# Last attention of a four-layer network: independent row minima, and one probability unit in four turned by a transposing transfer

### What is the reference?

```python
q = jnp.transpose(q * scale, (0, 2, 1, 3))
k = jnp.transpose(k, (0, 2, 1, 3))
v = jnp.transpose(v, (0, 2, 1, 3))
q = _fq_sym(q, axis=-1)          # rounded to 127 steps of the row's largest
k = _fq_sym(k, axis=-1)
v = _fq_sym(v, axis=2)
attn = jnp.einsum('bhqd,bhkd->bhqk', q, k)
attn = jax.nn.softmax(attn.astype(jnp.float32), axis=-1)
attn = _fq_unsigned(attn, axis=-1)   # s = max(attn) / 255; round(attn / s) * s
out = jnp.einsum('bhqk,bhkd->bhqd', attn, v)
```

### What does the change do?

In `attend3` both halves of a head take their own minimum of the negated, scaled scores (with the negative step alone); GpSimd takes the smaller one and adds the constant in one instruction, and the exponential has scale -1. The second half no longer waits for the first half's result. VectorE makes no copies any more. The odd unit of every second head (not among the first 16 units nor the last 4) is transposed by a transfer from SBUF to SBUF on the SP queue, straight into the room that the product with the values reads; the other units take TensorE and ScalarE as before. There are eight rooms each for counts and transposed counts, and the product runs six units behind. The row scaling and the stores move back accordingly. In the stage before, one small VectorE instruction a tile goes, since only one step is kept. Two orders move elsewhere: in `gqa` the rotation tables are made later on VectorE, before the first use; in `xatt2` GpSimd's addition of the output bias (`keep`) waits for the normalised rows and stands one place earlier.

```diff
@@ gqa, VectorE
-            for m, name in enumerate(("qn", "kn")):
...
-            last.then_inc(s["tables"], 1)
-            dve.wait_ge(s["tables"], 1)
+            def tables():
+                for m, name in enumerate(("qn", "kn")):
...
+                last.then_inc(s["tables"], 1)
@@ rope(t)
+                if t == 0:
+                    dve.wait_ge(s["tables"], 1)
@@ loop over i
                 at(scale, i + 3)
+                if i == -2:
+                    tables()
                 at(rope, i + 2)
@@ xatt2, GpSimd
             def keep(t):
+                pool.wait_ge(s["normed"], t + 1)
                 x_ready(pool, t)
...
                 at(squares, i + 3)
+                at(keep, i + 5)
                 at(rstd, i + 6)
-                at(keep, i + 6)
@@ qkv3, VectorE
-                nc.vector.tensor_scalar(steps[:, 0, t], step[:, 0:NH], HD ** -0.5, None, ALU.mult).then_inc(s["q_step"], 1)
-                nc.vector.tensor_scalar(steps[:, 1, t], step[:, 0:NH], HD ** -0.5, -1.0, ALU.mult, ALU.mult).then_inc(s["n_step"], 1)
+                nc.vector.tensor_scalar(steps[:, t], step[:, 0:NH], HD ** -0.5, -1.0, ALU.mult, ALU.mult).then_inc(s["n_step"], 1)
@@ attend3
-    KR, TR, DR = 8, 3, 16
+    KR, TR, ER = 8, 3, 8
+    LAG = 6
+    EVERY = 2
...
-        ex = sb("ex", [P, 4, UK], U16)
-        pw = sb("pw", [P, 4, UK // 2])
+        ex = sb("ex", [P, ER, UK], U16)
+        pw = sb("pw", [P, ER, UK // 2])
...
-        def on_dve(u):
-            return u % DR == DR - 1
+        def by_dma(u):
+            return u % 2 == 1 and u // 2 % EVERY == EVERY - 1 and 2 * ER <= u < NU - 4
+
+        turned_ahead = [sum(not by_dma(v) for v in range(u)) for u in range(NU)]
+        landed_ahead = [sum(by_dma(v) for v in range(u % ER, u, ER)) for u in range(NU)]
+
+        def counts_read(eng, u):
+            eng.wait_ge(s[f"landed{u // 2 % 4}"], (landed_ahead[u] + 1) * 16) if by_dma(u) else eng.wait_ge(s["turned"], turned_ahead[u] + 1)
+
+        def turned_kept(eng, u):
+            eng.wait_ge(s[f"landed{u // 2 % 4}"], (landed_ahead[u] + 1) * 16) if by_dma(u) else eng.wait_ge(s["evacuated"], turned_ahead[u] + 1)
@@ SP
+            def turn(u):
+                sp.wait_ge(s["exped"], u + 1)
+                if u >= ER:
+                    sp.wait_ge(s["attended"], u - ER + 1)
+                sp.dma_start_transpose(out=pT[u % ER], in_=ex[:, u % ER].bitcast(F16)).then_inc(s[f"landed{u // 2 % 4}"], 16)
...
-            for t in range(B):
-                if t + 2 < B:
-                    load(t + 2)
-                store(t)
+            for u in range(NU + LAG + 10):
+                t, at = u // UN, u % UN
+                if u < NU and by_dma(u):
+                    turn(u)
+                if at == UN - 1 and t + 2 < B:
+                    load(t + 2)
+                if t and at == LAG + 9:
+                    store(t - 1)
...
@@ GpSimd
-                nc.gpsimd.tensor_scalar(mx[:, t % 2, h, 2:3], mx[:, t % 2, h, 1:2], -1.0, LN255, ALU.mult, ALU.add).then_inc(s["bias"], 1)
+                nc.gpsimd.tensor_scalar(mx[:, t % 2, h, 2:3], mx[:, t % 2, h, 0:1], mx[:, t % 2, h, 1:2], LN255, ALU.min, ALU.add).then_inc(s["bias"], 1)
@@ ScalarE
-                if n >= 2:
-                    act.wait_ge(s["turned"], u - 2)
-                nc.scalar.activation(ex[:, u % 4:u % 4 + 2], kept[:, u % KR:u % KR + 2], ACT.Exp, bias=mx[:, t % 2, h, 2:3],
+                if u >= ER:
+                    counts_read(act, u - ER)
+                    counts_read(act, u - ER + 1)
+                nc.scalar.activation(ex[:, u % ER:u % ER + 2], kept[:, u % KR:u % KR + 2], ACT.Exp, bias=mx[:, t % 2, h, 2:3], scale=-1.0,
                                      accum_out=sums[:, t % 2, h:h + 1]).then_inc(s["exped"], 2)
...
-                    if u >= 0 and not on_dve(u):
+                    if u >= 0 and not by_dma(u):
                         evacuate(u)
@@ VectorE
                 dve.wait_ge(s["scores"], u + 1)
-                if half:
-                    dve.wait_ge(s["kept"], u)
                 if u >= KR:
                     dve.wait_ge(s["exped"], u - KR + 1)
-                nc.vector.tensor_tensor_reduce(kept[:, u % KR], S[:, u % 2], zero[:].to_broadcast([P, UK]), steps[:, 0, t, h:h + 1], best[:, 0:1] if half else -3.0e38,
-                                               ALU.add, ALU.max, best[:, half:half + 1]).then_inc(s["kept"], 1)
-            def evacuate(u):
-                dve.wait_ge(s["turned"], u + 1)
-                nc.vector.tensor_copy(pw[:, u % 4], TPW[:, u % TR]).then_inc(s["by_dve"], 1)
+                nc.vector.tensor_tensor_reduce(kept[:, u % KR], S[:, u % 2], zero[:].to_broadcast([P, UK]), steps[:, t, h:h + 1], 3.0e38,
+                                               ALU.add, ALU.min, best[:, half:half + 1]).then_inc(s["kept"], 1)
...
-                    if at == 4:
+                    if at == LAG + 2:
                         row_steps(t - 1)
-                    if at == 6:
+                    if at == LAG + 4:
                         scale_rows(t - 1)
-                    if at == 7:
+                    if at == LAG + 5:
                         scale_columns(t - 1)
@@ TensorE
             def turn(u):
+                rank = turned_ahead[u]
                 pe.wait_ge(s["exped"], u + 1)
-                if u >= TR:
-                    evacuated(pe, u - TR)
+                if rank >= TR:
+                    pe.wait_ge(s["evacuated"], rank - TR + 1)
...
-                evacuated(pe, u)
+                turned_kept(pe, u)
...
-            for u in range(NU + 2):
-                if u < NU:
+            for u in range(NU + LAG):
+                if u < NU and not by_dma(u):
                     turn(u)
                 if u + 5 < NU:
                     score(u + 5)
-                if u >= 2:
-                    attend(u - 2)
+                if u >= LAG:
+                    attend(u - LAG)
```

More of the change, by code:

```diff
@@ L875, in _ @@
             cos, sin = w("cos"), w("sin")
-            for m, name in enumerate(("qn", "kn")):
[L877 to L881, removed]
-            last.then_inc(s["tables"], 1)
-            dve.wait_ge(s["tables"], 1)
+            def tables():
+                for m, name in enumerate(("qn", "kn")):
+                    wn = w(name)
+                    nc.vector.tensor_tensor(rot[:, 2 * m, 0:half], cos, wn[:, 0:half], ALU.mult)
+                    nc.vector.tensor_tensor(rot[:, 2 * m, half:], cos, wn[:, half:], ALU.mult)
+                    nc.vector.scalar_tensor_tensor(rot[:, 2 * m + 1, 0:half], sin, -1.0, wn[:, half:], ALU.mult, ALU.mult)
+                    last = nc.vector.tensor_tensor(rot[:, 2 * m + 1, half:], sin, wn[:, 0:half], ALU.mult)
+                last.then_inc(s["tables"], 1)
             def stats(t):
@@ L2288, in qkv3 @@
             e_loaded0 e_loaded1 e_loaded2 e_loaded3 q_stored0 q_stored1 stats mean var rstd normed xT_psum xT qk_psum qk amax step_max recip
-            divided rounded q_step n_step q_placed kq k_hi k_r1 k_mid k_r2 k_lo v_psum v v_part v_range v_all v_scale v_recip v_divided v_done
+            divided rounded n_step q_placed kq k_hi k_r1 k_mid k_r2 k_lo v_psum v v_part v_range v_all v_scale v_recip v_divided v_done
             qT_psum qT kT_psum kT""")
@@ L2612, in attend3 @@
             weights_next q_loaded0 q_loaded1 o_stored0 o_stored1
-            zeroed scores kept bias exped turned by_act by_dve
+            zeroed scores kept bias exped turned evacuated landed0 landed1 landed2 landed3
             attended row_recip probs_step scaled o_done""")
         S = k["psum"][:, 0:4, :].rearrange("p (u b) c -> p u (b c)", b=2)
-        TPW = k["psum"][:, 4:7, :]
+        TPW = k["psum"][:, 4:4 + TR, :]
         TP = TPW.rearrange("p r c -> p (r c)").bitcast(BF16).rearrange("p (r c m) -> p r c m", r=TR, m=P)
@@ L2623, in attend3 @@
         tot = sb("tot", [P, 2, 2, NH])
-        ex = sb("ex", [P, 4, UK], U16)
-        pw = sb("pw", [P, 4, UK // 2])
+        ex = sb("ex", [P, ER, UK], U16)
+        pw = sb("pw", [P, ER, UK // 2])
         o = k["y"][:, hand["side"], 0:2 * D].rearrange("p (r d) -> p r d", r=2)
-        counts = [ex[:, r].bitcast(BF16) for r in range(4)]
-        pT = [pw[:, r].bitcast(F16).rearrange("p (c m) -> p c m", m=P) for r in range(4)]
+        counts = [ex[:, r].bitcast(BF16) for r in range(ER)]
+        pT = [pw[:, r].bitcast(F16).rearrange("p (c m) -> p c m", m=P) for r in range(ER)]
         block = ctx.enter_context(nc.Block())
-        def on_dve(u):
-            return u % DR == DR - 1
-        def evacuated(eng, u):
-            eng.wait_ge(s["by_dve"], (u + 1) // DR) if on_dve(u) else eng.wait_ge(s["by_act"], u + 1 - (u + 1) // DR)
+        def by_dma(u):
[6 more added lines that the diff above has]
+            eng.wait_ge(s[f"landed{u // 2 % 4}"], (landed_ahead[u] + 1) * 16) if by_dma(u) else eng.wait_ge(s["evacuated"], turned_ahead[u] + 1)
         @block.sync
@@ L2651, in _ @@
```

(46 more changed lines are left out.)

### What does the profiler show before the change?

The page is one execution under the profiler, slowest core; times in us unless marked ns, Lnnn a source line. Parts: engine busy times, 40 slices in busy tenths (PEclk is TensorE's granted clock), DMA queues, the critical chain, the costliest instruction groups (busy, mean ns, idle before and its releaser), DMA issues. The chain is left out here.

```text
span 2771.3 us, 52221 instructions
## 1 busy us (share of the span) xinstructions
PE 2384.0 (86%) x19970; PEld 1670.0 (60%) x19970; DVE 1848.9 (67%) x4516; ACT 1650.5 (60%) x3007; POOL 581.3 (21%) x658
## 2 busy tenths in 40 slices
PE   6978999998999978689798768888888888799999
PEld 4745676676566644467466645666665666566666
DVE  6847767764434279676575778999999999733321
ACT  4545657665333257444343459999999999722222
POOL 2214343331222123322232040000000000012111
PEclk9989999999999999899999999999999999999999
DMA  3120000000200020210101331000000000000000
GB/s 144 44 85 8 9 8 20 6 7 5 94 27 12 22 97 31 77 36 23 44 29 36 96 94 73 9 17 9 17 9 25 9 17 10 24 8 23 20 4 12
DMA packets 58951, 92.91 MB, mean 34 GB/s; under 512 B 5441, under 2 KB 54609, under 8 KB 57681
## 3 DMA queue, kind: packets, MB, share of 16 engines
q1 hardware_dynamic: 58704, 89.57, 9.6%
HBM read 66.48 MB, written 23.07 MB: 32 GB/s over the span
## 5 line engine op out<-in xcount | busy, mean ns | idle before, releaser
L2685 ACT ACTIVATE attend_ex<-arena,attend_mx 128x2048 uint16<-128x2048 f32 x256 | 535.3, 2091 | 1.6 <-PE psum L2776 1.0
L2776 PE MATMUL psum<-ident_b,attend_ex 128*128 128x128 bf16 x4096 | 316.9, 220 | 128.5 <-ACT attend_ex L2685 123.9
L2711 DVE CUSTOM_DVE_ANT_0 arena<-psum,attend_zero,attend_mx 128x1024 f32<-128x1024 f32 x256 | 343.7, 1342 | 57.4 <-PE psum L2767 43.8
L1510 PE MATMUL psum<-arena,moe_tokT 128*128 128x512 f32 (+2 forms) x896 | 361.6, 548 | 3.1 <-DVE moe_h L1397 3.0
L2711 DVE CUSTOM_DVE_ANT_0 arena<-psum,attend_zero,queries_step 128x1024 f32<-128x1024 f32 x256 | 327.5, 1279 | 6.3 <-PE psum L2767 6.3
L2776 PEld LDWEIGHTS psum<-ident_b,attend_ex 128*128 128x128 bf16 x4096 | 234.0, 98 | 152.4 <-ACT attend_ex L2685 151.2
L2767 PE MATMUL psum<-keys_turned,queries_ahead 96*128 96x512 bf16 x1024 | 310.0, 384 | 4.0 <-DVE attend_mx L2711 2.0
L2690 ACT COPY attend_pw<-psum 128x512 f32<-128x512 f32 x480 | 278.0, 667 | 1.0 <-PE psum L2776 1.0
L2786 PEld LDWEIGHTS psum<-values,attend_pw 128*128 128x128 f16 x4096 | 176.0, 96 | 141.9 <-issue 24.5
L1510 PEld LDWEIGHTS psum<-arena,moe_tokT 128*128 128x128 f32 x896 | 166.3, 192 | 139.3 <-issue 120.9
L1397 DVE TENSOR_TENSOR moe_h<-moe_sg,psum 128x512 f32<-128x512 f32 (+1 forms) x112 | 69.9, 625 | 266.3 <-PE psum L1510 259.4
(11 more groups left out here) (453 smaller groups left out, 4660.8 us busy)
## 6 DMA issues: line engine op xcount, KB each, us to landing
residual<-stored_rows SPq DMA_DIRECT2D x48, 128.0 KB, 1.7
queries_turned<-queries_rows SPq DMA_DIRECT2D x16, 384.0 KB, 3.1
queries_ahead<-queries_turned SPq DMA_DIRECT2D x16, 384.0 KB, 3.3
arena<-in_moe SPq DMA_DIRECT2D x1, 5704.0 KB, 18.2
arena<-in_gqa SPq DMA_DIRECT2D x1, 5440.0 KB, 17.6
arena<-in_moe SPq DMA_DIRECT2D x1, 4360.0 KB, 13.9
xatt_ct<-in_ctx_T SPq DMA_DIRECT2D x32, 128.0 KB, 2.3
residual<-stored_rows SPq DMA_DIRECT2D x16, 256.0 KB, 2.1
```

What stands on the lines that cost most here:

```text
L1510: last = nc.tensor.matmul(bank[:, q % 2, 0:size], tokT[:, i % 2, j, ic], wt[:, ic, at:at + size], start=ic == 0, stop=ic == DC - 1)
L2685: nc.scalar.activation(ex[:, u % 4:u % 4 + 2], kept[:, u % KR:u % KR + 2], ACT.Exp, bias=mx[:, t % 2, h, 2:3], accum_out=sums[:, t % 2, h: ...
L2711: nc.vector.tensor_tensor_reduce(kept[:, u % KR], S[:, u % 2], zero[:].to_broadcast([P, UK]), steps[:, 0, t, h:h + 1], best[:, 0:1] if hal ...
L2776: last = nc.tensor.transpose(TP[:, u % TR, c], counts[u % 4][:, c * P:(c + 1) * P], k["ident_b"][:])
```

### What were the times without the change?

| | |
|---|---|
| time, median of 3 runs | 2766.62 us (2766.49 to 2766.64) |
| profiled execution | 2773.17 us, span 2771.3 us |
| mean granted TensorE clock | 0.970 |
| busy over the span | PE 86%, DVE 67%, ACT 60%, POOL 21% |
| stretch 1800 to 1900 us (in `attend3`) | ACT busy 100.00 us, DVE 92.62 us, PE 80.71 us, DMA share 0.05 |
| `attend3`: first exponential starts, last copy starts | 1662.9 us, 2407.4 us |

### Faster or slower?

New time over old: 0.9849, so faster.

| | before | after |
|---|---|---|
| time, median | 2766.63 us (4 runs, 2766.49 to 2768.20) | 2725.07 us (4 runs, 2722.95 to 2727.82) |
| ratio after to before, 95% interval | | 0.9849 [0.9832, 0.9866] |
| profiled execution, span | 2773.17 us, 2771.3 us | 2726.59 us, 2724.6 us |
| `attend3`, first to last start of an exponential | 741.5 us | 709.6 us |
| first exponential starts | 1662.9 us | 1648.2 us |

By the medians the kernel became 41.6 us faster, 1.5%. The last two lines are read from the two profiled executions, which lie 46.6 us apart: 31.9 us of that lie between the first and the last exponential of the attention, and 14.7 us ahead of the first one.

A forecast was written before the change was run, and what follows sets the result against it. ScalarE was taken to bound the last attention, before and after: 2766.6 - 45 = 2722 us, with 2 us back for edge units and 1 or 2 us gained by the moved orders; range 2702 to 2764 us.

The forecast's parts named there:

- the two moved orders: Order changes in `gqa` and `xatt2`, ahead of the last attention: claimed to be worth 1 or 2 us.
- ScalarE's head falls from 2.88 to 2.71 us: Last attention: every fourth unit leaves ScalarE's copies for a transfer, claimed to save 45 us over 256 heads.
- the loss of a quarter of TensorE's transposes: Last attention: TensorE loses a quarter of its transposes and was said not to bind; no time was assigned.
- The 2.88 us of before: Last attention: mean ScalarE head before the change, 2.94 - 0.47/8 us; 256 heads make about 738 us.
- The second half's wait must go: Last attention, VectorE: independent minima remove a 0.15 us wait, giving 2 x 1.27 = 2.54 us a head plus row scaling.
- The transfer may take longer than the 5.4 us at hand: Last attention, open term: 256 KB take 2.2 us by bytes, a transposing transfer maybe longer; one comes every 5.4 us.
- The rival's mechanism: Last attention: transfers holding their queue 7 us need 861 us in a 738 us stage, kernel near 2890 us; slower 0.18.

### Why was the prediction right in its total and wrong in two of its terms?

The forecast was 2722 us (2702 to 2764), and 2725.07 us was measured. The main cause is the one named: ScalarE set the pace of the last attention, and for 123 of the 512 units the copy out of PSUM went to a transfer. With all units turned by TensorE again, and the rest of the change kept, the kernel took 2771.03 us, 0.1% above the kernel before; with the transfers it takes 2725.07 us. But two terms of the sum were mis-sized, in opposite directions: the attention gained 31.9 us and not 45, and the two moved orders 6.9 us and not 1 or 2. They cancelled in part, so it is partly luck that the total came within 3 us.

1. *ScalarE's head falls from 2.88 to 2.71 us, 45 us in 256 heads (0.176 us a head before rounding).* The step was right where nothing disturbs it: 2.94 and 2.46 us in turn. But from the first to the last exponential only 31.9 us were gained. The prediction took the loss of a quarter of TensorE's transposes as harmless, since TensorE doesn't bind. It does not bind by its busy time; but with the transposes went the work that kept its gaps short. Ahead of a head's transposes it waited at most 0.63 us before, and 0.87 to 1.08 us in 93 places after; right behind such gaps its granted clock fell to 1.2 GHz 16 times in the stage. (Before, it fell twice, each time behind a wait of 1.02 us for the row scaling.) Each time transposes and scores came late and two of ScalarE's heads lost about 1.0 us together. With transposes that nobody reads placed in those gaps the clock stayed at 2.4 GHz, first to last exponential took 694.1 instead of 709.6 us, and the kernel 2711.26 us. That is 2.72 us for each of 255 steps, against 2.71 forecast, and 47 us less than before in this stage, against 45. The 2.88 us of before was a little low, as the stage took 741.5 us, 2.91 us a step: at each of 15 tile boundaries one step took 3.2 instead of 2.94 us, some 4 us in all, which the forecast had not counted and which the moved row scaling largely removed.

2. *The two moved orders are worth 1 or 2 us.* Alone, on the kernel before, they were worth 6.9 us (4.4 to 9.4 us). The prediction gave no working for this term; what mattered was which instruction ran beside which. In `xatt2` GpSimd's addition of the bias ran from 1242.50 to 1243.23 us, and VectorE's multiplication of two numbers a row, started at 1242.56 us, took 0.70 us; where the addition stands earlier, the same instruction takes 0.17 us. VectorE's instruction was that long in 12 of 16 tiles before and in none after. TensorE waits for what follows it: the wait ahead of the transposes of `xatt_qkp` was 0.69 us there and 0.16 us after, and from the first to the last start of these transposes it was 159.6 us before, 154.3 us after and 154.2 us with the two orders alone, so some 5.3 us less. For the tables in `gqa` an estimate is the 1.2 us by which they stood ahead of the first statistics. The Trainium skill, "SBUF — State Buffer", section "Who interferes with whom", says that VectorE's `tensor_scalar` can contend with GpSimd for a shared pair of ports, and that the one that comes second is blocked until the first is done; the trace agrees, 0.70 us beside the addition against 0.17 us without.

3. *The second half's wait must go, or VectorE cannot keep up: by the prediction's numbers it would need 1.42 + 1.27 + 0.08 = 2.77 us a head, more than ScalarE.* Not borne out. Halves that don't wait start 1.21 us apart, not 1.27: that figure was the step behind a second half, which took 1.34 us with its starting value from the first, and 1.28 us once that value was a constant, wait or no wait. With the second half waiting again, VectorE needs 1.42 + 1.21 + 0.08 = 2.71 us, level with ScalarE, and the kernel took 2728.78 us; about 2743 us would have followed from the prediction's numbers. Whether the wait costs some 3 us or nothing is inside the intervals.

4. *The transfer may take longer than the 5.4 us at hand and turn the sign.* It landed in 3.1 us (3.0 to 4.7), against 8 us until its product is wanted. TensorE's product with the values waited 8.6 us in the whole stage, all of it put down to the row scaling, and ScalarE's undisturbed steps of 2.94 and 2.46 us leave no room for a wait on a transfer. The rival's mechanism never came into play.

5. *The sum.* The terms found add up to 31.9 + 6.9 = 38.8 us of 41.6 us. The rest was not isolated; it is about as large as the spread of the runs after (2722.95 to 2727.82 us). The 14.7 us ahead of the attention in the two profiled executions are more than those 6.9 us, and the profiled execution of before was itself 6.5 us above its median. Of the 14.7 us, 6.5 lie between `xatt2` and the first exponential (337.9 us before, 331.4 us after). The execution with the two orders alone is as short there (330.7 us) and keeps the small VectorE instruction that the change drops, so that instruction does not explain them; the cause stays open.

### What carries over to other kernels?

When work is taken from TensorE because it isn't the bound, look at the length of its waits and not only at its busy share, which was 79% here with 16 falls of the clock and with none: in a chain where another engine waits for its result within each round, a fall of its clock comes out on the engine that binds, here 15 us of 47. Look at the granted clock in short stretches of the new trace; work that nobody reads, placed in the gaps, shows in one run what the falls cost. And where an instruction takes four times as long in one kernel as elsewhere, look at what the other engine does at that moment: moving that may be worth more than removing instructions.

### What did the runs show of the hardware?

- A granted clock that falls behind a gap of about 1 us: gaps of 0.92, 0.98 and 0.99 us (1979.77, 1985.20 and 1990.62 us) left it at 1.00, the next one of 0.99 us at 1996.05 us was followed by 0.50. What made that one differ is open. Of 93 gaps of 0.87 to 1.08 us ahead of transposes, 16 were followed by a fall; of the 15 waits of about 1.02 us for the row scaling in the kernel before, two; of the gaps of 0.64 us at most in the kernel after without transfers, none. The length of the one gap does not decide it alone: with the second half's wait put back, two of nine falls came behind gaps of 0.65 us, and eight of the 16 came 6.8 us behind TensorE's wait of 0.55 us for the row scaling.
- The transposing transfer of 256 KB from SBUF to SBUF landed in 3.1 us; plain transfers of 256 KB of this kernel landed in 2.1 to 3.7 us. It comes as about 1056 packets, under 512 B each (135,328 such packets after, 5,441 before, 123 transfers). The queue's share of the 16 DMA engines rose from 9.6% of 2771.3 us to 17.1% of 2724.6 us, about 200 us for 32.3 MB, where the 89.6 MB of before took 266 us: an estimate from that is twice the engine time for each byte. The Trainium skill, "Advanced Engine Details and Errata", section "X-Bar Transpose (TRN2)", says that transposing transfers are as fast as ordinary ones; by landing time the trace agrees (3.1 against 2.1 to 3.7 us), by engine time here it doesn't, and the measurement decides.
- With neither a waiting half nor a starting value from the other half, VectorE's reduction took 1281 ns, as the first halves did before (1279 ns); the second halves had taken 1342 ns.
